# Early-fusion block: the shared expert's first layer as two schedule items, layer norms applied tile by tile, one table load moved

**Profile.** One profiled execution on the slowest core, in us unless ns is written; L12 is line 12 of the kernel. 1 busy time (PEld: TensorE's weight loads), 2 busy tenths in 40 slices (PEclk: granted clock), 3 DMA queues, 4 the chain that ended last, 5 costly groups with the idle time before them and its releaser, 6 DMA issues.

```text
span 758.9 us, 8347 instructions
## 1 busy us (share of the span) xinstructions
PE 585.2 (77%) x2190; PEld 326.7 (43%) x2190; DVE 434.0 (57%) x672; ACT 253.9 (33%) x521; POOL 368.2 (49%) x355
## 2 busy tenths in 40 slices
PE   3851756775699857869397499928999999999992
PEld 2520424442243622327132264624666666666651
DVE  4248769998899986999789736201222222222220
ACT  0356464435634366333433121002222222222220
POOL 3118677674956656658645406751333223322331
PEclk9965675897799987989799599968999999999997
DMA  5035799424051430616200079631222322232221
GB/s 146 1 98 113 202 302 253 98 88 103 13 112 55 111 66 3 134 46 144 66 1 0 0 256 368 225 121 29 46 43 43 54 43 42 45 55 42 42 43 23
DMA packets 44017, 69.75 MB, mean 92 GB/s; under 512 B 6246, under 2 KB 31591, under 8 KB 43585
## 3 DMA queue, kind: packets, MB, share of 16 engines
q1 hardware_dynamic: 33566, 57.85, 28.2%
q0 software_dynamic: 8624, 10.36, 8.3%
q10 hardware_dynamic: 1778, 0.96, 0.5%
HBM read 35.35 MB, written 17.85 MB: 70 GB/s over the span
## 4 chain that ended last, share of the span: by engine, by line
PE 45%; DVE 24%; issue 15%; POOL 7%; ACT 4%; DMA 2%; DVEq 1%; SPq 1%; POOLq 0%; ACTq 0%
PE psum L885 18%; PE psum L904 9%; DVE ring L1168 8%; DVE ring L1184 7%; POOL sorted_x L679 5%; DVE gated L1311 3%; PE psum L786 2%; PE psum L894 2%; DVE tanh_h L1304 2%; PE psum L856 2%; PE psum L721 2%; PE psum L824 1%; PE psum L846 1%; PE psum L875 1%; PE psum L743 1%
## 5 line engine op out<-in xcount | busy, mean ns | idle before, releaser
L626 POOL TENSOR_TENSOR ring<-ring,bc 128x512 f32<-128x512 f32 (+1 forms) x144 | 208.6, 1454 | 105.7 <-DVE ring L1184 88.8
L1184 DVE TENSOR_TENSOR_SCAN ring<-psum,after_image,ring 128x512 f32<-128x512 f32 x128 | 163.4, 1277 | 16.8 <-ACT psum L963 9.4
L963 ACT ACTIVATE psum<-repeated,a_neg 128x512 f32<-128x512 f32 (+1 forms) x160 | 99.0, 627 | 141.9 <-DVE ring L1184 141.6
L608 POOL DMA_INDIRECT out<-ry,aim x39 | 61.2, 1569 | 163.0 <-ACT ry L1103 151.0
L1168 DVE TENSOR_TENSOR ring<-repeated,bc 128x512 f32<-128x512 f32 x128 | 100.3, 784 | 5.2 <-issue 5.2
L1391 DVE TENSOR_TENSOR rgate<-rsilu,psum 128x512 f32<-128x512 f32 x39 | 26.8, 688 | 128.5 <-PE psum L885 128.5
L721 PE MATMUL psum<-ring,red 128*32 128x512 f32 (+1 forms) x320 | 50.7, 705 | 53.8 <-POOL ring L626 53.6
L885 PE MATMUL psum<-w1r,xgT 128*128 x156 | 75.6, 608 | 1.7 <-issue 1.5
L904 PE MATMUL psum<-w2r,rgT 128*128 x312 | 73.9, 380 | 1.5 <-DVE rgT L1395 1.5
L885 PE MATMUL psum<-w3r,xgT 128*128 x156 | 73.5, 593 | 0.0
L846 PE MATMUL psum<-x2T,w1s 128*128 128x512 f32 (+1 forms) x160 | 70.0, 563 | 4.4 <-DVE tanh_h L1304 4.1
(11 more groups left out here) (157 smaller groups left out, 683.5 us busy)
## 6 DMA issues: line engine op xcount, KB each, us to landing
repeated<-steps_in SPq DMA_DIRECT2D x32, 512.0 KB, 8.7
bc<-bc_rows SPq DMA_DIRECT2D x16, 512.0 KB, 4.1
sorted_x<-x_all SPq DMA_DIRECT2D x1, 5418.0 KB, 28.6
xg<-sorted_x SPq DMA_DIRECT2D x40, 129.0 KB, 2.5
w1r<-in_w SPq DMA_DIRECT2D x8, 512.0 KB, 7.3
w3r<-in_w SPq DMA_DIRECT2D x8, 512.0 KB, 11.1
w2r<-in_w SPq DMA_DIRECT2D x8, 512.0 KB, 11.6
out<-h_all SPq DMA_DIRECT2D x4, 512.0 KB
```

What stands on the lines that cost most here:

```text
L608: pool.indirect_dma_start(a["out"], bass.IndirectOffsetOnAxis(ap=aim[:, j:j + 1], axis=0), ry[:, j % 2, :], None, bounds_check=TOKENS + SP ...
L626: nc.gpsimd.tensor_tensor(r, r, c, ALU.mult).then_inc(hc_ready, 1)
L963: ins = nc.scalar.activation(out, src, ACT.Exp, scale=a_neg[:, h, j, q:q + 1])
L1184: v.tensor_tensor_scan(r, decay[i % 2][:, 0:len(js) * WIDTH[s]], r, start, ALU.mult, ALU.add).then_inc(state_ready, 1)
```

**Old kernel.**

- median of 3 runs: 763.26 us
- profiled execution: its own time / span: 760.7 us / 758.9 us
- scan of the text segments (118 to 432 us): VectorE busy: 283.1 of 314 us
- same stretch: TensorE 229.6, ScalarE 132.3, GpSimd 199.9: us busy
- rest of the shared expert, routing (432 to 513 us): TensorE: 62.8 of 81 us
- routed experts (513 to 759 us): TensorE: 230.3 of 246 us

**Computes.**

```python
h = tokenizer(image patches), 4 x 37 rows of 256   # layernorm, product, layernorm, position
h = concat(h, text embedding, 4 x 512 rows)        # three tables, three products
# first block: a selective scan over each sequence
x = layernorm(h)
delta = softplus(x @ W_delta.T + b_delta); Bt = x @ W_B.T; Ct = x @ W_C.T
state = exp(delta * A) * state + (delta * x) * Bt   # 256 x 16 states, step by step in time
h = h + (state . Ct + D_param * x)
# second block: 2 shared experts, and 8 routed experts of which each token takes 2
x = layernorm(h)
shared = sum(silu(x @ sw1.T) * (x @ sw3.T) @ sw2.T for 2 experts)
top2 = top_k(x @ router_w.T + expert_bias, 2); gates = softmax
h = h + shared + sum(gate * expert(x))              # fp32 throughout
```

**Modification.** The `hidden` item is split in two: in `up`, TensorE does the two products and ScalarE the tanh; in `gate`, placed a step behind, VectorE does its two instructions. Beside the scan the norms become one item for the statistics and one for each tile, spread over several steps, and transposes wait for their own tile alone. The load of ScalarE's logarithm table moves from the softplus to the first step of segments 2 and 3; the one in segment 1 goes. After the last step of the scan, `up` and `gate` alternate, as `hidden` did.

```diff
-AHEAD = {"norm1": (3, 5), "xtrans": (6, 7), "zproj": (7, 9), "bcproj": (9, 10), "softplus": (8, 11), "delta": (11, 13)}
-BEHIND = {"ytrans": (6, 8), "norm2": (8, 10), "second": (10, 13)}
+AHEAD = {"norm1": (1, 6), "xtrans": (6, 8), "zproj": (8, 10), "bcproj": (10, 11), "softplus": (9, 12), "delta": (12, 14)}
+BEHIND = {"ytrans": (6, 8), "norm2": (8, 13), "second": (10, 16), "up": (15, 30), "gate": (16, 31)}
...
-    {"embed": (0, 5), "norm1": (5, 7), "xtrans": (7, 8), "zproj": (8, 10), "bcproj": (10, 11), "softplus": (9, 12),
-     "delta": (12, 14), "ytrans": (6, 8), "norm2": (9, 11), "second": (11, 14), "hidden": (14, 31),
+    {"embed": (0, 5), "norm1": (5, 9), "xtrans": (6, 10), "zproj": (10, 12), "bcproj": (12, 13), "softplus": (11, 14),
+     "delta": (14, 16), "ytrans": (6, 8), "norm2": (10, 13), "second": (12, 16), "up": (15, 30), "gate": (16, 31),
...
-    {"down": (0, 8), **AHEAD, **BEHIND, "hidden": (13, 31)},
-    {"down": (0, 8), **BEHIND, "hidden": (13, 31)},
+    {"down": (0, 8), **AHEAD, **BEHIND},
+    {"down": (0, 8), **BEHIND},
...
-            out["norm2"] = [("stats2", p), ("norm2", p)]
+            out["norm2"] = [("stats2", p)] + [("norm2", p, k) for k in range(nk)]
...
-            out["hidden"] = [("hidden", p, j) for j in range(NSH * KH)]
+            out["up"] = [("up", p, j) for j in range(NSH * KH)]
+            out["gate"] = [("gate", p, j) for j in range(NSH * KH)]
...
-        "hidden": [("hidden", last, j) for j in range(NSH * KH)],
+        "hidden": [(x, last, j) for j in range(NSH * KH) for x in ("up", "gate")],
...
# TensorE, transposes of both norms
-                    pe.wait_ge(normed, normed_by[("norm1", s)])
+                    pe.wait_ge(normed, normed_by[("norm1", s, k)])
...
-                elif kind == "hidden":
+                elif kind == "up":
...
# ScalarE, in the scan's step n, behind the decays
+                if n in FIRST[2:SEGS - 1]:
+                    nc.scalar.preload_act_table_set(LOGS)
...
# ScalarE, norm1 and norm2
-                    act.wait_ge(shift_ready, normed_by[x])
-                    for k, t in enumerate(ts):
-                        last = nc.scalar.activation(dst[0:n, k, 0:D], h_all[0:n, t, :], ACT.Identity,
-                                                    bias=shift_by[0:n, k:k + 1], scale=rstd[0:n, k:k + 1])
-                    last.then_inc(normed, 1)
+                    if k == 0:
+                        act.wait_ge(shift_ready, 1 + sum(normed_by[y] < normed_by[x] and y[2] == 0 for y in normed_by))
+                    nc.scalar.activation(dst, h_all[0:n, t, :], ACT.Identity,
+                                         bias=shift_by[0:n, k:k + 1], scale=rstd[0:n, k:k + 1]).then_inc(normed, 1)
...
# ScalarE, softplus
-                    if s >= 2 and h == 0:
-                        nc.scalar.preload_act_table_set(LOGS)
...
# VectorE
-                elif kind == "hidden":
+                elif kind == "gate":
```

More of the change, by code:

```diff
@@ L90 @@
 BEFORE = [("image", 1), ("gather", 4), ("image", 5), ("embed", 2), ("image", 2), ("embed", 1), ("image", 3),
-          ("embed", 4), ("norm1", 2), ("xtrans", 2), ("zproj", 2), ("bcproj", 1), ("embed", 1), ("softplus", 6),
-          ("delta", 4), ("next_norm1", 2), ("next_xtrans", 4)]
-AHEAD = {"norm1": (3, 5), "xtrans": (6, 7), "zproj": (7, 9), "bcproj": (9, 10), "softplus": (8, 11), "delta": (11, 13)}
-BEHIND = {"ytrans": (6, 8), "norm2": (8, 10), "second": (10, 13)}
+          ("embed", 4), ("norm1", 3), ("xtrans", 2), ("zproj", 2), ("bcproj", 1), ("embed", 1), ("softplus", 6),
+          ("delta", 4), ("next_norm1", 5), ("next_xtrans", 4)]
+AHEAD = {"norm1": (1, 6), "xtrans": (6, 8), "zproj": (8, 10), "bcproj": (10, 11), "softplus": (9, 12), "delta": (12, 14)}
+BEHIND = {"ytrans": (6, 8), "norm2": (8, 13), "second": (10, 16), "up": (15, 30), "gate": (16, 31)}
 LATER = {"gather": (8, 13), "embed_next": (14, 30)}
@@ L98 @@
     {"zproj": (1, 3), "bcproj": (3, 4), "softplus": (2, 5), "delta": (5, 7), "gather": (8, 16)},
-    {"embed": (0, 5), "norm1": (5, 7), "xtrans": (7, 8), "zproj": (8, 10), "bcproj": (10, 11), "softplus": (9, 12),
-     "delta": (12, 14), "ytrans": (6, 8), "norm2": (9, 11), "second": (11, 14), "hidden": (14, 31),
+    {"embed": (0, 5), "norm1": (5, 9), "xtrans": (6, 10), "zproj": (10, 12), "bcproj": (12, 13), "softplus": (11, 14),
+     "delta": (14, 16), "ytrans": (6, 8), "norm2": (10, 13), "second": (12, 16), "up": (15, 30), "gate": (16, 31),
      "gather": (9, 14), "embed_next": (16, 30)},
-    {"down": (0, 4), **AHEAD, **BEHIND, **LATER, "hidden": (13, 31)},
-    {"down": (0, 8), **AHEAD, **BEHIND, "hidden": (13, 31)},
-    {"down": (0, 8), **BEHIND, "hidden": (13, 31)},
-]
-AFTER = [("ytrans", 4), ("norm2", 1), ("down", 2), ("norm2", 1), ("second", 6), ("choose", 1), ("down", 2),
-         ("route", 1), ("hidden", 8), ("down_last", 4)]
+    {"down": (0, 4), **AHEAD, **BEHIND, **LATER},
+    {"down": (0, 8), **AHEAD, **BEHIND},
+    {"down": (0, 8), **BEHIND},
+]
+AFTER = [("ytrans", 4), ("norm2", 1), ("down", 2), ("norm2", 4), ("second", 6), ("choose", 1), ("down", 2),
+         ("route", 1), ("hidden", 16), ("down_last", 4)]
 def schedule():
@@ L152, in prepare @@
     def prepare(s):
-        return {"norm1": [("stats1", s), ("norm1", s)],
+        return {"norm1": [("stats1", s)] + [("norm1", s, k) for k in range(len(tiles_of(s)))],
                 "xtrans": [("xtrans", s, k) for k in range(len(tiles_of(s)))],
@@ L175, in schedule @@
     after = take(AFTER, {
-        "ytrans": [("ytrans", last, k) for k in range(KT)], "norm2": [("stats2", last), ("norm2", last)],
+        "ytrans": [("ytrans", last, k) for k in range(KT)], "norm2": [("stats2", last)] + [("norm2", last, k) for k in range(KT)],
         "second": [("x2trans", last, k) for k in range(KT)] + [("scores", last), ("logits", last)],
@@ L194, in embed_scan_moe @@
             order[x] = len(order)
-        elif x[0] == "hidden":
+        elif x[0] == "up":
             order[("up1",) + x[1:]] = len(order)
@@ L564, in _ @@
             last = SEGS - 1
-            sp.wait_ge(normed, normed_by[("norm2", last)])
+            sp.wait_ge(normed, normed_by[("norm2", last, KT - 1)])
             all_taken(sp, "ytrans", last)
@@ L633, in item @@
                         n, cols = rows_of(x[1]), len(tiles_of(x[1]))
-                        k = normed_by[("norm" + x[0][-1], x[1])]
+                        k = normed_by[("norm" + x[0][-1], x[1], 0)]
                         if k > 1:
@@ L810, in item @@
                     f = enter(x)
-                    pe.wait_ge(normed, normed_by[("norm2", s)])
+                    pe.wait_ge(normed, normed_by[("norm2", s, k)])
                     for h in range(DH):
@@ L1000, in item @@
                 elif kind in ("norm1", "norm2"):
-                    s = x[1]
+                    s, k = x[1:]
                     n = rows_of(s)
-                    ts = tiles_of(s)
-                    dst = x2_all[:, ts[0]:ts[-1] + 1, :] if kind == "norm2" else xn_text if s else xn_image
-                    if kind == "norm2" and s == BLANK_SEG:
+                    t = tiles_of(s)[k]
+                    dst = x2_all[0:n, t, 0:D] if kind == "norm2" else xn_text[0:n, k, :] if s else xn_image[0:n, k, :]
+                    if kind == "norm2" and s == BLANK_SEG and k == 0:
                         act.wait_ge(zero_out, 32)
-                    act.wait_ge(shift_ready, normed_by[x])
-                    for k, t in enumerate(ts):
-                        last = nc.scalar.activation(dst[0:n, k, 0:D], h_all[0:n, t, :], ACT.Identity,
-                                                    bias=shift_by[0:n, k:k + 1], scale=rstd[0:n, k:k + 1])
-                    last.then_inc(normed, 1)
+                    if k == 0:
+                        act.wait_ge(shift_ready, 1 + sum(normed_by[y] < normed_by[x] and y[2] == 0 for y in normed_by))
+                    nc.scalar.activation(dst, h_all[0:n, t, :], ACT.Identity,
+                                         bias=shift_by[0:n, k:k + 1], scale=rstd[0:n, k:k + 1]).then_inc(normed, 1)
                 elif kind == "zproj":
@@ L1204, in stats @@
                 n = rows_of(s)
-                k = normed_by[("norm" + x[0][-1], s)]
-                if k > 1:
-                    dve.wait_ge(shift_ready, k - 1)
+                first = normed_by[("norm" + x[0][-1], s, 0)]
+                done = sum(normed_by[y] < first and y[2] == 0 for y in normed_by)
+                if done:
+                    dve.wait_ge(shift_ready, done)
                 ts = tiles_of(s)
```

**Outcome.** Run time went down by 1.7%.

The kernel after takes 749.52 us (median of 4 runs, 746.71 to 752.28) against 763.31 us for the kernel before in the same comparison: a ratio of 0.9829, interval 0.9802 to 0.9857, so it is faster by 1.7%. Its profiled execution took 750.53 us, with a span of 748.7 us.

The account below looks back on a forecast made before the run. The prediction took VectorE to set the pace in the text segments, so only its idle time there could be won: 17 us of shorter waits and tail, less 2 us of new waits, 763 - 15 = 748 us, range 739 to 757.

Parts of the forecast that it names:

- Waits of the first gates for their tanh: Text segments, VectorE: 7.2 us of waits in two segments; with the gate a step behind, 7 us counted as won.
- Waits of the text scans for decays: Text segments 2 to 4, VectorE: of 5.75 us, half counted as won, 3 us, since spread tiles share steps with the softplus.
- Waits for the transposes of the scan's output: VectorE's addition waits 7.5 us for transposes behind norm1's on TensorE; with norm1 applied earlier, 5 us counted as won.
- The tail: Transposes that begin after one tile were to shorten it by about 1 us.
- The long products of segments 1 and 2: VectorE, ahead of a first gate: a 4.71 us product instead of 0.67 hides a tanh wait, cause unknown; 1 us counted.
- New small waits: PSUM banks held a step longer and the softplus a step later may cost 2 us.
- The feared way: Steps 9 to 11: ScalarE overloaded, TensorE waiting for banks; decays late, 24 us lost against 17 won, giving 770 us.

**Why the time came out as predicted, and which steps of the reasoning did not hold.**

The prediction was 748 us (739 to 757), from 17 us won less 2 us lost. The kernel took 749.52 us against 763.31 us, 13.8 us less. The place was right: VectorE sets the pace of the scan, its idle time there is what was won, and nothing behind the scan gave it back. By the two profiles, which differ by 10.2 us in all since the scan began 2.8 us later in the new one, the scan got 13.6 us shorter (378.8 to 365.2) and the stretch behind it 0.6 us longer. Within the scan VectorE's idle time fell by 15.2 us (46.0 to 30.9), and its instructions, which the prediction took to stay the same, took 1.6 us more (332.7 to 334.3).

**The main cause was named wrongly.** The prediction gave 7 us to the gate (VectorE's two instructions on a block of the shared expert) that stands one step behind its tanh, taking some 4 us to pass in that step. A step is 1.95 us by its own rows (1.28 + 0.67), too little for waits of 3.8 and 3.4 us. That part alone, put into the kernel before, gave no measurable gain: 762.6 us, a ratio of 0.9997 (0.9966 to 1.0028). VectorE's wait of 7.2 us for tanh went, but the text segments' scans waited 13.5 us for decays instead of 9.4, since ScalarE works its list in order and the next decay stood behind the scores and logits of the same chain; the scan got only 1.9 us shorter.

The main cause is that scores, logits and the first products of the shared expert stand two to three steps later, so that more of the scan stands beside the chain that they lie in. From the second norm's statistics to the first tanh a chain through GpSimd, ScalarE and TensorE takes 17.2 us before and 17.3 us after in segment 3, and 14.2 and 15.9 us in segment 4; VectorE had five scans to do between the statistics and the first gate and has eight now, two of the three by the later place and one by the gate's step. With everything else of the change kept and only these items packed back to about their old steps, the kernel took 758.42 us (ratio 0.9930, 0.9900 to 0.9959), so 0.0101 of 763 us, some 7.7 of the 13.1 us of the ratio, went again, and VectorE waited 10.1 us for two first tanhs where it had waited 0.6 us. The number of scans orders the waits: with six, seven and eight of them (items packed back; gate in the step of its tanh; the full change) the first tanhs of segments 3 and 4 made VectorE wait 10.1, 6.1 and 0.6 us. A part of the 10.1 us is TensorE's clock: in segment 3 the first four products took 3.78 us at a granted clock of 0.50, against 1.98 us at 1.00 in the full change, so up to 1.8 us of the wait are the clock's. That profile was the slowest of eight executions, but the three fastest took 754 us, still more than any of the full change (752.28 at most).

**The other parts, each undone in the new kernel.** With the gate back in the step of its tanh the kernel took 752.85 us (0.9880, 0.9863 to 0.9896), 3 to 4 us more: the step between them pays once the chain has room. With the logarithm table's load back in the softplus it took 752.72 us (0.9881, 0.9864 to 0.9897), 3 to 4 us more, of which the trace shows 2.3 us in the scan; the prediction had not counted this term at all. Both intervals lie just clear of the full change's (0.9802 to 0.9857), which was measured on its own and not again beside them. With the norms applied in one step again it took 752.23 us, but the interval of its ratio (0.9799 to 0.9886) holds that of the full change, so the spreading of the norms has no measured share of its own; its trace, of the slowest of four executions, shows 3.0 us. These shares add to more than the gain; that they are partly the same wait, taken out of different places of one chain, is likely but not shown.

**Term by term.** Waits of the first gates for their tanh: 7 us counted, 6.6 us won (7.2 to 0.6), of which the step between tanh and gate, taken out of the full change, gave back 2.7 us in segment 3 and 2.8 us in segment 4. Waits of the text scans for decays: 3 us counted, 5.1 us won (9.4 to 4.3). The prediction took most of the 15.1 us for the image segment's, but 9.4 of them stood in the text segments; and it gave the term to the spread norms alone, while with the norms in one step the waits came back only to 7.1 us. Waits for the transposes of the scan's output: 5 us counted, 3.2 us won within the scan (7.5 to 4.3). The tail: 1 us counted, none seen (0.6 us more). The long products of segments 1 and 2: 1 us counted, none won. Over all text segments the products took 100.3 us before and 100.3 us after. In segment 2 the longest went from 4.71 to 7.14 us: it began while GpSimd ran two-input products without a gap and ended behind their row, and both products for the next segment now fell into that row. So VectorE's instructions there took 1.7 us more (84.2 to 86.0), and of 4.4 us of idle time (6.5 to 2.1) only 2.7 us were won. Segment 1 won 1.7 us; segments 3 and 4, which have no gathers, won 6.2 and 3.6 us. New small waits: 2 us lost were counted, and no new kind of wait of VectorE shows in the scan; the 1.6 us by which its instructions got longer stand in their place.

**The feared way did not come.** ScalarE was to be overloaded in steps 9 to 11, with decays late by 2 us in three steps of four segments. All waits of the text scans for decays together are 4.3 us.

So the sum was close because the waits had been listed rightly on the engine that bounds the stretch. That it came out within 1.5 us is partly luck: too much for the transposes, the tail and the products was made up in part by too little for the decays, and the credit for the largest term went to a part that showed no gain without the rest.

What stays open: how much the spread norms give by themselves, what the later place of the items would give in the kernel before without the other parts, which was not run, and what would break the rows of GpSimd's products. Spreading the four gathers over twelve steps did not (751.68 us, ratio 0.9864, 0.9847 to 0.9882, not told apart from the full change).

**What to carry to other kernels.**

When an in-order list of side work stands beside a loop that bounds the time, measure the latency of the whole side chain (here 14 to 17 us in segments 3 and 4) and count the loop steps (here 1.95 us each) between its head and the point where the bounding engine asks for its end; placing the consumer later pays until the steps cover the chain (here up to eight steps; more were not tried). Moving only the last consumer by a step does nothing if something the loop itself needs stands behind the same chain on another engine: its wait takes the place of the one removed. A cost on an engine with idle time, such as a table load, still counts when it lies inside such a chain: loads of 1.28 us, put back in three segments, cost 3 to 4 us in all.

**What the runs showed of the hardware that was not expected.**

A VectorE product of two operands from SBUF takes 0.67 us, but it took 7.14 us while GpSimd ran six two-input products back to back from 201.85 to 209.23 us; VectorE's next scan began at 209.71 us. It did not get in between two of them. Where GpSimd issued a gather between its products, VectorE's product ended (2.09, 1.64 and 1.05 us in the steps ahead). The Trainium skill, page "SBUF — State Buffer", section "SBUF: two separate sides", says that VectorE and GpSimd share a port pair by an exclusive lock, held for a whole instruction, and that a VectorE operation with two SBUF inputs takes it too. By that rule the trace agrees, with 7.14 us as the number, and it adds that a waiting VectorE did not come first at the end of each GpSimd instruction. That is not so every time: in segment 3 of the same execution VectorE's products took 0.72 and 0.66 us beside a row of four GpSimd products without a gap, and that row took 5.94 us, where a row of four that VectorE waited out took 4.95 us. VectorE's product of 0.72 us had begun 0.17 us ahead of the end of the GpSimd product then running, and the one of 7.14 us 0.48 us ahead of it; whether that decides is not shown.

```profile
281.55 5.94 POOL L627 TENSOR_TENSOR ring<-ring,bc 128x512 f32<-128x512 f32 x4
...
282.65 0.72 DVE L1168 TENSOR_TENSOR ring<-repeated,bc 128x512 f32<-128x512 f32 x1
```

TensorE's four matmuls of the scores, which lie in the chain, took 1.88 us in one segment and 3.57 us in the next of the same execution (the kernel with the split alone). The busy times of each engine, the granted clock (the figure behind POOL's) and the DMA share, by stretch:

```profile
core 0: us, PE busy (x) PEld busy (x) DVE busy (x) ACT busy (x) POOL busy (x), PEclk, DMA share, GB/s
288.00:292.00 4.00, 0.77 (x4) 0.72 (x4) 2.04 (x3) 4.00 (x8) 4.00 (x3) 0.50 0.07 16
...
295.40:297.40 2.00, 1.88 (x4) 0.30 (x4) 2.00 (x2) 0.53 (x2) 1.79 (x2) 1.00 0.00 0
370.00:374.00 4.00, 2.51 (x12) 0.92 (x12) 2.98 (x5) 3.26 (x7) 3.91 (x4) 0.50 0.01 2
...
376.00:380.00 4.00, 3.57 (x4) 0.39 (x4) 1.87 (x2) 0.84 (x2) 2.30 (x2) 0.54 0.01 2
```

The granted clock was 1.00 (2.4 GHz) under the first and 0.54, nearly all at half (1.2 GHz), under the second; TensorE had waited 5.9 and 10.5 us for the norm ahead of its transposes. The length of that wait does not decide it: in the kernel before the same two waits were 5.9 and 10.5 us, and the scores took 3.57 and 1.88 us. At the lower clock these four matmuls, which the chain waits for, are 1.7 us longer.

A table load on ScalarE took 1.28 us, and the next instruction began 0.02 us behind its end (both lines of the kernel before):

```profile
280.08 1.28 ACT L1042 ACT_TABLE_LOAD   x1
281.38 1.15 ACT L1045 ACTIVATE aux<-steps_in 128x512 f32<-128x512 f32 x2
```

The Trainium skill, page "ScalarE: Activation LUTs", section "What ACT_TABLE_LOAD costs", states about 1283 ns for the load, with which the trace agrees (1.28 us), and a drain of about 1380 ns on top, which does not show in these lines; here the measurement decides.
